# Seven three-pass products in 64-column halves, both normalisations on ScalarE, and a new order of the turn

## The edit

Three things are done at once. `product` can split its 128 columns into two 64-column matmuls with the same moving data, and seven products of a turn are called so: up5, up10, up11, all three of the keys, and q0. The normalisations move from DVE's (x - mean) * rstd to ACT's Identity(rstd * x + shift), where POOL makes shift = 0 - mean * rstd in two more steps after each root. And the orders of all five engines, with RING, are new.

```diff
-            def product(out, weights, inputs, start=True, stop=True):
-
+            def product(out, weights, inputs, parts):
+
+                width = 128 // parts
                 for n, (w, x) in enumerate(((0, 0), (0, 1), (1, 0))):
-                    ins = nc.tensor.matmul(out, weights(w), inputs(x), start=start and n == 0, stop=stop and n == 2)
+                    for part in range(parts):
+                        r = slice(width * part, width * part + width)
+                        ins = nc.tensor.matmul(out[r, :], weights(w)[:, r], inputs(x), start=n == 0, stop=n == 2)
                 return ins
...
-            def keys(s, c):
-                project(s, f"k{c}", HEADS * D + c * 128).then_inc(k_filled, 1)
+            def keys(s, c, parts=1):
+                project(s, f"k{c}", HEADS * D + c * 128, parts).then_inc(k_filled, 1)
...
+            def normalise(dst, src, rs, shift, ready, done, s):
+                act.wait_ge(ready, s + 1)
+                for t in range(TILES):
+                    ins = nc.scalar.activation(dst[:, t, :], src[:, t, :], ACT.Identity, bias=shift[:, t:t + 1],
+                                               scale=rs[:, t:t + 1])
+                ins.then_inc(done, 1)
+
+            def second_normalise(s):
+                if not first(s):
+                    act.wait_ge(T2_filled, s)
+                normalise(that, x1, rs2, shift2, shifted2, that_done, s)
...
-            def normalise(dst, src, mv, rs, rstd, done, s):
-                dve.wait_ge(rstd, s + 1)
-                for t in range(TILES):
-                    ins = nc.vector.tensor_scalar(dst[:, t, :], src[:, t, :], mv[:, t, 0:1], rs[:, t:t + 1],
-                                                  ALU.subtract, ALU.mult)
-                ins.then_inc(done, 1)
...
                     dve.wait_ge(acc_done, (i - 1) * E + 1)
+                if not first(i):
+                    dve.wait_ge(that_done, i)
                 dve.wait_ge(xb_done, i + 1)
                 dve.wait_ge(out_filled, i + 1)
...
                 nc.gpsimd.tensor_tensor(rs[:, :], ve[:, :], minus_half[:, :], ALU.pow).then_inc(rstd, 1)
 
+            def shift_by_mean(mv, rs, shift, rstd, scaled, shifted, s):
+                pool.wait_ge(rstd, s + 1)
+                nc.gpsimd.tensor_tensor(shift[:, :], mv[:, :, 0], rs[:, :], ALU.mult).then_inc(scaled, 1)
+                pool.wait_ge(scaled, s + 1)
+                nc.gpsimd.tensor_tensor(shift[:, :], zero[:, :], shift[:, :], ALU.subtract).then_inc(shifted, 1)
```

More of the change, by code:

```diff
@@ L68 @@
 RING_BANKS = 3
[L69 to L72, removed]
+RING = (("up0", 0), ("q1", 3), ("up1", 0), ("up2", 0), ("up3", 0), ("up4", 0), ("q2", 3), ("down0", 0), ("up5", 0),
+        ("up6", 0), ("up7", 0), ("up8", 0), ("up9", 0), ("up10", 0), ("up11", 0), ("out", 1), ("v0", 3), ("down1",
+        0), ("v1", 3), ("v2", 3), ("v3", 3), ("down2", 0), ("T1", 4), ("T2", 1), ("down3", 0), ("k0", 4), ("gate",
+        1), ("k1", 4), ("k2", 4), ("q0", 4))
 DEPTH = 4
@@ L131, in metaformer_block @@
         bias = sb("bias", [128, 4, N])
+        zero = sb("zero", [LANES, TILES])
         minus_half = sb("minus_half", [LANES, TILES])
@@ L144, in metaformer_block @@
         rs1, rs2 = sb("rs1", [LANES, TILES]), sb("rs2", [LANES, TILES])
+        shift1 = sb("shift1", [LANES, TILES])
+        shift2 = sb("shift2", [LANES, TILES])
         xhat = sb("xhat", [LANES, TILES, C])
@@ L192, in metaformer_block @@
         rstd1 = sem("rstd1")
+        scaled1 = sem("scaled1")
+        shifted1 = sem("shifted1")
         xhat_done = sem("xhat_done")
@@ L228, in metaformer_block @@
         rstd2 = sem("rstd2")
+        scaled2 = sem("scaled2")
+        shifted2 = sem("shifted2")
         that_done = sem("that_done")
@@ L306, in load_x @@
             def load_x(s):
+                a, b = rows(x, s)
                 if first(s):
@@ L310, in load_x @@
                     sp.wait_ge(xhat_done, s)
-                move(pieces(x_in, *rows(x, s)), x_loaded, True)
+                move(pieces(x_in, a, b), x_loaded, True)
             def load_residual(s):
+                a, b = rows(x, s)
                 if first(s):
@@ L317, in load_residual @@
                     sp.wait_ge(xb_done, s)
-                move(pieces(xr, *rows(x, s)), xr_loaded, True)
+                move(pieces(xr, a, b), xr_loaded, True)
             def key_blocks(s):
-                sp.wait_ge(k_copied, (s + 1) * CHUNKS)
+                made, used = (s + 1) * CHUNKS, s * PAIRS if isinstance(s, int) else sp.to_reg(s * PAIRS)
+                sp.wait_ge(k_copied, made)
                 if not first(s):
-                    sp.wait_ge(scores_done, s * PAIRS)
+                    sp.wait_ge(scores_done, used)
                 spread_keys()
             def value_blocks(s):
-                sp.wait_ge(v_copied, (s + 1) * PAIRS)
+                made, used = (s + 1) * PAIRS, s * PAIRS if isinstance(s, int) else sp.to_reg(s * PAIRS)
+                sp.wait_ge(v_copied, made)
                 if not first(s):
-                    sp.wait_ge(heads_done, s * PAIRS)
+                    sp.wait_ge(heads_done, used)
                 spread_values()
             def store(s):
+                a, b = rows(out, s)
                 sp.wait_ge(acc_done, (s + 1) * E)
-                move(pieces(acc, *rows(out, s)), stored, False)
+                move(pieces(acc, a, b), stored, False)
             def turn(d):
+                if valid(d + 4):
+                    load_x(d + 4)
                 if valid(d + 2):
                     value_blocks(d + 2)
+                if valid(d + 4):
+                    key_blocks(d + 4)
+                if valid(d + 2):
                     load_residual(d + 2)
[L340 to L343, removed]
                 if valid(d):
@@ L383, in transpose_tiles, with project @@
                 return ins
-            def project(s, name, col):
+            def project(s, name, col, parts):
                 ps = take(s, name)
                 pe.wait_ge(xT_done, s + 1)
-                return product(ps[:, 0:T], lambda n: wqkv_hl[n][:, col:col + 128], lambda n: xT[n][:, 0:T])
+                return product(ps[:, 0:T], lambda n: wqkv_hl[n][:, col:col + 128], lambda n: xT[n][:, 0:T], parts)
             def first_norm(s):
@@ L396, in second_norm, with queries @@
                 transpose_tiles(take(s, "T2"), that, flat).then_inc(T2_filled, 1)
-            def keys(s, c):
-                project(s, f"k{c}", HEADS * D + c * 128).then_inc(k_filled, 1)
-            def queries(s, c):
-                project(s, f"q{c}", c * 128).then_inc(q_filled, 1)
+            def keys(s, c, parts=1):
+                project(s, f"k{c}", HEADS * D + c * 128, parts).then_inc(k_filled, 1)
+            def queries(s, c, parts=1):
+                project(s, f"q{c}", c * 128, parts).then_inc(q_filled, 1)
             def values(s, n):
@@ L473, in gate_scores, with ffn_up @@
                 ins.then_inc(gate_filled, 1)
-            def ffn_up(s, n):
+            def ffn_up(s, n, parts=1):
                 ps = take(s, f"up{n}")
@@ L479, in ffn_up @@
                 product(ps[:, 0:T], lambda h: w1_hl[h][:, n * 128:(n + 1) * 128],
-                        lambda h: tT[h][:, 0:T]).then_inc(up_filled, 1)
+                        lambda h: tT[h][:, 0:T], parts).then_inc(up_filled, 1)
             def ffn_down(s, e):
@@ L509, in turn @@
                 if valid(d):
-                    ffn_up(d, 8)
+                    ffn_up(d, 0)
+                if valid(d + 3):
+                    queries(d + 3, 1)
+                if valid(d + 2):
+                    turn_probs(d + 2, 0)
+                if valid(d):
+                    ffn_up(d, 1)
                 if valid(d + 1):
                     attend(d + 1, 3)
+                if valid(d):
+                    ffn_up(d, 2)
+                    ffn_up(d, 3)
                 if valid(d + 2):
-                    turn_probs(d + 2, 0)
+                    turn_probs(d + 2, 1)
+                if valid(d):
+                    ffn_up(d, 4)
                 if valid(d + 3):
-                    queries(d + 3, 0)
-                    keys(d + 3, 1)
+                    queries(d + 3, 2)
+                if valid(d):
+                    ffn_down(d, 0)
+                    ffn_up(d, 5, 2)
+                if valid(d + 3):
+                    scores(d + 3, 0)
+                if valid(d):
+                    ffn_up(d, 6)
+                    ffn_up(d, 7)
+                    ffn_up(d, 8)
+                if valid(d + 2):
+                    turn_probs(d + 2, 2)
+                if valid(d):
+                    ffn_up(d, 9)
+                if valid(d + 3):
+                    scores(d + 3, 1)
+                if valid(d):
+                    ffn_up(d, 10, 2)
+                    ffn_up(d, 11, 2)
+                if valid(d + 1):
+                    out_project(d + 1)
+                if valid(d + 3):
+                    values(d + 3, 0)
```

(164 more changed lines are left out.)

15 lines of the change are left out of this document (2 added, 13 removed).

## The computation

```python
x = x + conv(_ln_c(x))            # conv: the windowed attention below
    x = roll(x, (-3, -3)); q, k, v = split(x @ w_qkv.T)        # in windows of 49
    dots = q @ k.T * scale + pos_emb[rel] + mask
    out = roll((softmax(dots) @ v) @ w_out.T + b_out, (3, 3))
t = x
t = t + ffn(_ln_t(t))
    probs = softmax(t @ gate_w + gate_b); masked = top 2 of probs, normalised
    h = gelu(t @ w1[e] + b1[e]); y = h @ w2[e] + b2[e]         # for each expert e
    out = sum over e of masked[e] * y[e]
_ln(v) = (v - mean(v)) / sqrt(var(v) + eps)
```

## Where the time went without the edit

| | |
|---|---|
| time, median of 3 runs | 4646.16 us (4643.88 to 4649.11) |
| profiled execution: its time / its span | 4636.5 us / 4634.6 us |
| granted TensorE clock, mean | 0.999 |
| busy: PE, DVE, ACT, POOL | 97%, 79%, 68%, 45% |
| DVE, the normalising lines (L759), both | 372.0 + 136.2 us |
| ACT, table loads before gelu / before exponentials | 255 / 252 times, 1283 ns each |
| DMA engines, mean share busy over the span | about 35% |

### Profiler output for the unedited kernel

The page is one execution under the profiler, slowest core; times in us unless marked ns, Lnnn a source line. Parts: engine busy times, 40 slices in busy tenths (PEclk is TensorE's granted clock), DMA queues, the critical chain, the costliest instruction groups (busy, mean ns, idle before and its releaser), DMA issues.

```text
span 4634.6 us, 177112 instructions
## 1 busy us (share of the span) xinstructions
PE 4480.7 (97%) x66308; PEld 3357.1 (72%) x66308; DVE 3677.7 (79%) x9894; ACT 3134.1 (68%) x5758; POOL 2078.8 (45%) x2190
## 2 busy tenths in 40 slices
PE   5999999999999999999999999999999999999998
PEld 3777777777777777777777777777777777777776
DVE  6878878887888788878887888788878887888785
ACT  3666666666666666666666666667666666676665
POOL 2444444444444444444444444444444444444444
PEclk9999999999999999999999999999999999999999
DMA  3433333333333333333333333333333333333332
GB/s 74 83 74 69 69 82 74 69 70 81 74 69 71 81 73 69 72 80 73 69 73 80 73 69 74 80 72 69 74 79 72 69 74 80 72 69 74 80 72 43
DMA packets 373104, 339.23 MB, mean 73 GB/s; under 512 B 191724, under 2 KB 372972, under 8 KB 373069
## 3 DMA queue, kind: packets, MB, share of 16 engines
q1 hardware_dynamic: 370168, 337.12, 34.7%
q10 hardware_dynamic: 2900, 1.61, 0.1%
HBM read 40.92 MB, written 19.27 MB: 13 GB/s over the span
## 4 chain that ended last, share of the span: by engine, by line
PE 42%; SPq 27%; DVE 17%; issue 8%; DMA 5%; DVEq 1%; ACT 0%; POOL 0%; POOLq 0%; ACTq 0%
SPq L292 14%; PE mm L371 14%; SPq L287 12%; PE ps_s L427 10%; PE ps_o L451 7%; PE mm L488 7%; DVE xhat L759 5%; DMA x_in<-in_x 4%; DVE that L759 2%; DVE prob L777 2%; PE ps_pt L436 2%; DVE st L750 2%; DVE rowsum L794 2%; PE mm L382 1%; DVE tT_low L856 1%
## 5 line engine op out<-in xcount | busy, mean ns | idle before, releaser
L672 ACT ACTIVATE hT<-mm,drop 128x392 f32<-128x392 f32 x1536 | 850.7, 587 | 425.6 <-PE mm L371 405.8
L488 PE MATMUL mm<-w2s,hT 128*64 128x96 f32 x24576 | 1124.2, 248 | 1.5 <-ACT hT L672 1.4
L488 PEld LDWEIGHTS mm<-w2s,hT 128*64 128x64 f32 x24576 | 1051.2, 137 | 86.8 <-issue 82.1
L1013 POOL TENSOR_TENSOR yb<-yb,b2s 128x384 f32<-128x384 f32 x512 | 586.4, 1145 | 1053.9 <-ACT yb L605 1053.7
L1021 POOL TENSOR_TENSOR yb<-yb,gate 128x384 f32<-128x384 f32 x512 | 535.5, 1046 | 581.8 <-DVE gate L890 551.7
L427 PE MATMUL ps_s<-kd,q 128*64 128x196 f32 x6144 | 617.2, 334 | 95.2 <-DMA kd<-k 77.4
L605 ACT ACTIVATE yb<-mm 128x384 f32<-128x384 f32 x512 | 251.0, 490 | 533.8 <-PE mm L488 533.8
L427 PEld LDWEIGHTS ps_s<-kd,q 128*64 128x64 f32 x6144 | 410.9, 135 | 238.6 <-issue 130.3
L371 PE MATMUL mm<-tT_high,w_high 97*128 97x392 f16 x1536 | 514.1, 335 | 3.7 <-ACT hT L672 1.7
L371 PE MATMUL mm<-tT_high,w_low 97*128 97x392 f16 x1536 | 505.1, 329 | 0.0
L371 PE MATMUL mm<-tT_low,w_high 97*128 97x392 f16 x1536 | 505.0, 329 | 0.0
(11 more groups left out here) (123 smaller groups left out, 7936.2 us busy)
## 6 DMA issues: line engine op xcount, KB each, us to landing
vd<-v SPq DMA_DIRECT2D x512, 384.0 KB, 6.1
kd<-k SPq DMA_DIRECT2D x512, 147.0 KB, 2.9
x_in<-in_x SPq DMA_DIRECT2D x384, 42.0 KB
xr<-in_x SPq DMA_DIRECT2D x384, 42.0 KB
out<-acc SPq DMA_DIRECT2D x384, 42.0 KB
x_in<-in_x SPq DMA_DIRECT2D x128, 21.0 KB
xr<-in_x SPq DMA_DIRECT2D x128, 21.0 KB
out<-acc SPq DMA_DIRECT2D x128, 21.0 KB
```

The costliest lines, as they stand in the source:

```text
L488: ins = nc.tensor.matmul(ps[lanes, t * C:(t + 1) * C], hT[:, e * EC + j, tokens], w2s[:, e * EC + j, :], start=(j == 0), stop=(j == EC - 1))
L672: nc.scalar.activation(hT[:, n, 0:T], mm[bank(f"up{n}")][:, 0:T], ACT.Gelu, scale=drop[:, 1:2]).then_inc(gelu_done, 1)
L1013: nc.gpsimd.tensor_tensor(yb[e][:, :, :], yb[e][:, :, :], b2s[:, e:e + 1, :].broadcast_to([LANES, TILES, C]), ALU.add).then_inc(biased_don ...
```

## On the chip

Run time went down by 5.2%.

The changed kernel takes 4407.01 us (median of 4 runs, 4403.99 to 4407.84) where the kernel before takes 4645.57 us in the same series. The ratio is 0.9484, with a 95% interval of 0.9468 to 0.9501, so it is 239 us or 5.2% faster. The forecast was 4359 us with a range of 4310 to 4450 us.

The account below looks back on a forecast made before the run. The prediction took TensorE to bound the kernel, busy for 97% of the span. From 4646 us it took 235 for width switches and 77 for the spread keys' wait, added 25 for new waits: about 4359 us, range 4310 to 4450.

Parts of the forecast that it names:

- The price of a width switch: On TensorE, one run of 64-column among 128-column matmuls costs about 0.23 us; 8 fewer in each of 128 turns remove 235 us.
- The premise that TensorE bounds the kernel before: TensorE is busy for 97% of the span, other engines have time over (DVE 79%, ACT 68%); only its losses between matmuls count.
- The term for the spread keys' wait: Before the scores: last keys are made at the end of the turn before, so the 77 us wait should go.
- The allowance of 25 us for new waits: Anywhere in the new order: 25 us added to the sum for all new waits together.
- Moving the normalisations to ACT: Both leave DVE (508 us); ACT gets some 300 us of small instructions; this only loosens waits, as neither engine bounds the kernel.
- what was forecast of table loads: On ACT, exponentials and gelus alternate once a turn instead of twice, dropping half of 507 table loads, about 325 us.
- The way to the other side: TensorE waits 3 us each turn for the second normalisation's tile; 384 us outweigh the gain, giving 4718 us; chance of slower 0.05.

## Looking back

### Why the prediction was right in its range, and where it was off

**The main cause.** The 239 us come from two things on TensorE's path, less what a new wait took back. Fewer changes between 128-column and 64-column matmuls are worth about 224 us: of the 12 runs of 64-column work in a turn (stretches of it between 128-column matmuls) 8 are gone. A closed loop of the kernel before, through SP's queue, the load of x and DVE, was opened by issuing x and the keys ahead of the residual's x: 117 us, measured in the kernel before with that move alone; the changed kernel too issues the residual's x last of the three. A new loop, through SP's queue and the value blocks, cost 78 us, measured by leaving the residual's loads out of the changed kernel. Filling and emptying the pipeline cost 24 us more: 102.3 us instead of 78.6 us are left of the span beside 128 steady turns, for the two kernels compared below. 4644 - 117 - 224 + 78 + 24 = 4405 us, against 4407 us measured. That this sum closes proves nothing by itself, as its terms are the steps of one chain of measured kernels; the 117 and the 78 us each rest on one edit, while the 224 and the 24 us are read between two kernels that differ in more.

**The range was met, in part by luck.** The forecast was 4646 - 235 - 77 + 25 = 4359 us. The switches were 11 us below their term, opening the old loop 40 us above it, and the new costs 77 us above theirs (78 + 24 for 25). The second error hid half of the third.

**The price of a width switch was right on average.** The prediction took 0.23 us for each run of 64-column matmuls among 128-column ones, from the distances between starts, and 235 us for 8 runs. In two kernels TensorE has no regular wait: the kernel before with only SP's order moved, at 34.74 us a turn with 12 runs, and the changed kernel without the residual's loads, at 32.99 us with 4. The difference, 1.75 us or 224 us in all, is 0.22 us a run. It is not the same for every run. The changed kernel with its seven products whole has 8 runs and takes 34.00 us a turn, so the 4 runs that the order alone removed gave 0.18 us each and the 4 that the halves removed 0.25 us each. Nine products halved in the kernel before, where that removed 6 runs, gave 0.25 us each as well, once SP's order no longer held the turn (33.21 us a turn). Splitting itself cost nothing that shows: a pass of a split product starts 0.17 us after the last one, as a whole one does. The Trainium skill, TensorEngine Tiling (Array Packing), section Key Properties, says that a change of the tiling mode drains the array. The trace agrees that such a change costs time: the start after it is 0.25 us on, instead of 0.17 us.

**The premise that TensorE bounds the kernel before, since the other engines have time over, failed.** All engines were below 80% but TensorE, and yet a loop held the period. Nine products in halves, put into the kernel before and nothing else, brought 44 us; with SP's order moved first, the same halves brought 186 us. This is that loop in the chain of waits of the kernel before (start us, us, what), one turn:

```profile
2321.49 0.86 PE ps_o L451 x24
2322.37 0.67 SPq L287
...
2327.26 1.30 SPq L292
...
2333.53 1.55 DMA x_in<-in_x
2335.11 0.75 DVE st L750 x4
...
2336.32 0.93 DVE that L759 x4
...
2340.92 1.24 DVE xhat L759 x2
...
2342.64 0.88 DVE prob L777 x2
2343.56 1.22 PE ps_s L427 x12
...
2357.05 0.86 PE ps_o L451 x24
```

The last attend of a strip (2321.49) frees the value blocks of the next one; SP spreads them, loads the residual's x, then x; DVE makes statistics, does both normalisations and the first logits; the second scores of TensorE (2343.56) can only then start, and its work up to the last attend closes the loop, 35.6 us round. The keys hang on the same queue, behind x. With x and the keys issued ahead of the residual's x the kernel took 4527.05 us instead of 4644, and TensorE became 97% of the chain, where it had been 42% with SP's queue at 27% and DVE at 17%.

**The term for the spread keys' wait, 77 us, was too small for the loop that it belonged to.** The prediction took the idle time that the waits of the kernel before put down to the keys. The same loop also held TensorE at the next scores, through DVE's logits. The waits show that at the weight loads of the scores (us in total, times, longest):

```profile
PEld ps_s L427 <- DVE prob L777: 68.5, 130, 2.3
```

Opening the loop gave 117 us. That the wait for the keys would end was right (4.5 us in 3 times are left), but the prediction's reason, that the keys are made a turn earlier, was not separated from SP's new order, which ended it in the kernel before without any new order of the keys.

**The allowance of 25 us for new waits is the step that failed most.** It stood for all new waits. One of them alone, for the value blocks, cost 78 us: without the loads of the residual's x, which stand ahead of the values in SP's queue, the changed kernel took 4328.68 us instead of 4407. The chain of waits of the changed kernel has that loop, 33.6 us round:

```profile
2310.98 0.51 ACT k L624
2311.51 0.66 SPq L289
...
2321.94 0.64 SPq L294
...
2324.90 6.93 DMA vd<-v
2331.87 0.91 PE ps_o L467 x24
...
2344.61 0.51 ACT k L624
...
2358.51 6.90 DMA vd<-v
2365.45 0.91 PE ps_o L467 x24
```

The keys are spread once the last of them is copied; the residual's x, the store and x follow in SP's one queue, and the values come last, 10 us behind. They land at 2331.87 and the first attend starts then. The prediction looked at when the keys would be ready and not at what stands behind them in the queue. The 63 us of idle time in the waits is again less than what the wait was worth. Leaving the loads out also lowers the traffic (320 instead of 339 MB), but the values did not land faster once issued (6.5 against 5.6 us), so the earlier issue is the likelier cause. Moving the residual's loads behind the values in the changed kernel would settle it and was not tried.

**Moving the normalisations to ACT was to do no more than loosen the waits; in the new order it changed nothing.** With both back on DVE, in the new order, the kernel took 4400.85 us, 6 us less, and its turn was as long (33.66 against 33.65 us). ACT paid 391 us in small instructions (196.0 + 195.0) where about 300 was estimated, and got back what was forecast of table loads: 256 instead of 510, at 1283 ns each. The fewer table loads were there in both kernels and were not tried alone. Nor were the normalisations moved in the old order, where they stood in the loop above (0.93 and 0.50 + 1.24 us of it a turn), nor in a kernel without the new wait; so what the move is worth there stays open.

**The way to the other side**, a late second normalisation, did not come about: TensorE waited 2.4 us in all for `that`, in 2 turns.

### What to carry to other kernels

Price a switch between matmul widths from the distance between starts, here 0.18 to 0.25 us for a run and back, and place or split work so that equal widths stand together. Before counting TensorE's savings at face value, follow the chain over a whole turn: where it leaves TensorE and comes back, a loop sets the period, and work saved on TensorE beside the loop turns into a wait. Transfers that share an issuing queue with the loop's are part of it; let the least urgent one (here the residual's x) go last. In the kernel before that alone was worth 117 us, and 304 us together with nine products in halves, which is more than the whole change gave.

### What the runs showed of the hardware

A DVE instruction can take twice its time when POOL works beside it. In the changed kernel's timelines, the same subtraction on DVE:

```profile
2323.70 1.55 DVE L817 TENSOR_TENSOR prob<-prob,rowmax 128x588 f32<-128x588 f32 x1
...
2328.05 0.77 DVE L817 TENSOR_TENSOR prob<-prob,rowmax 128x588 f32<-128x588 f32 x1
```

and POOL meanwhile:

```profile
2323.63 0.99 POOL L1064 TENSOR_TENSOR acc<-x,yb 128x384 f32<-128x384 f32 x1
...
2328.11 0.77 POOL L1025 TENSOR_TENSOR shift<-zero,shift 128x4 f32<-128x4 f32 x1
```

It takes 1.55 us when it begins 0.07 us after a POOL instruction over 384 columns, and ends 0.63 us after that does; it takes 0.77 us beside a POOL step over 4 columns. In the same run the 135 subtractions that met no POOL instruction at all took 0.77 or 0.78 us each. Over the run its mean went from 776 to 962 ns, and the scaling of the probabilities from 843 to 1014 ns, with no change in what they do. The Trainium skill, SBUF — State Buffer, section SBUF: two separate sides, says that one port pair is shared by the two engines under an exclusive lock, which the one that starts first holds for its whole instruction, be it a GpSimd instruction or a DVE one in a two-port mode or with two SBUF inputs. The trace agrees for this subtraction, which has two inputs. The first normalisation on DVE has one tensor input and was lengthened too: 785 ns a piece in the kernel before, where the 14 of 512 that met no POOL instruction took 0.32 to 0.33 us, and 318 ns in the new order with the work of both engines placed otherwise. Whether it ran in a two-port mode no run shows. In the loop of the kernel before, its four pieces took 2.96 us in a turn (from 2339.21), beside POOL's work.

The granted clock fell in the head of the changed kernel, after TensorE had waited there for values and copies. Mean over 60 to 100 us (columns: window, us, busy of PE, PEld, DVE, ACT, POOL, granted clock, DMA share, GB/s):

```profile
60.00:100.00 40.00, 28.56 (x284) 20.95 (x284) 26.46 (x56) 16.28 (x38) 2.19 (x4) 0.83 0.34 76
```

In the timeline TensorE waits 3.0 us, then 1.3 us, and after that the passes of split products start 0.30 to 0.33 us apart, twice the usual:

```profile
58.63 0.35 PE L428 MATMUL mm<-wqkv_high,xT_high 96*64 96x384 f16 x2 [3.04 <-ACT v L624]
...
62.06 0.54 PE L387 MATMUL mm<-xT_high,wqkv_high 96*64 96x392 f16 x2 [1.33 <-DVE xT_low L878]
62.36 0.56 PE L387 MATMUL mm<-xT_low,wqkv_high 96*64 96x392 f16 x2
62.69 0.56 PE L387 MATMUL mm<-xT_high,wqkv_low 96*64 96x392 f16 x2
```

That is the lower level, 1.2 instead of 2.4 GHz. The kernel before had 0.96 in the same window. It is a part of what head and tail cost more; how much was not measured by itself.
